# A router's transposes, logits and peak one slot later, in two classes of runs

## The chip, the cores and the metric

The kernel runs on one core of a Trainium2 chip. The metric is the device time of one execution in microseconds (us), from the first to the last instruction with what lies around them. An execution does one whole forward pass over 8 sequences of 512 tokens. TensorE is called PE here, its weight loads PEld, VectorE DVE, ScalarE ACT, GpSimd POOL, and the queue that starts most of the DMAs is SyncE's, SP.

## The reference

Three residual blocks over x of 8 x 512 tokens x 128 channels, fp32: half a mixture-of-experts block, a Mamba-2 style mixer, half a mixture-of-experts block again (the same weights).

```
x = x + 0.5 * ffn(layernorm(x))
x = x + mixer(layernorm(x))
x = x + 0.5 * ffn(layernorm(x))
...
ffn(xf):  probs = softmax(xf @ router_w + router_b)           # 64 experts
          tw, ti = top_k(probs, 8);  tw = tw / sum(tw)
          routed = sum over 64 experts of weight * (silu(xf @ W1 + B1) @ W2 + B2)   # hidden 32 each
          shared = sum over 2 shared experts of (silu(xf @ SW1 + SB1) @ SW2 + SB2)  # hidden 256 each
mixer(u): z, xBC, dt = u @ W_in.T;  xBC = silu(causal conv of 4 taps);  dt = softplus(dt + dt_bias)
          state space scan with 4 heads of 64 channels and 128 states;  y * silu(z), rms norm, @ W_out.T
```

All 64 experts are computed for every token; a weight of zero removes those that were not chosen.

## The kernel before

**Runs and slots.** The mixture-of-experts block of one sequence is a run. There are 16 runs: run (0, b) is the first block of sequence b, run (1, b) the last one. A run has 20 blocks of 128 hidden channels (4 of the shared experts, 16 of the routed ones), and each block is a slot, so the program counts 320 slots, and run r starts at slot 20 r. In slot n PE computes the up projection of block n (`up`, L374 to L376: three fp32r matmuls of 128x512, the high and low halves of the operands), ACT the silu (L542), DVE the product with the gate weights (L691, `gated`), and PE, three slots later, the down projection (L388, two passes) into one accumulator (`LAG = 3`). `up(n)` takes the bank of block n - 3, so it waits for `gated(n - 3)`.

**What is spread over the slots.** Every engine executes one loop over the slots, in order: first its part of the block, then the mixer steps due in that slot, then the router steps due in it, and on PE last the down projection. A mixer of sequence b is anchored at slot 31 + 30 b, and a table MT gives the slot of each of its steps, counted from the anchor. The router of run r prepares that run's normalised rows and gate weights ahead of slot 20 r, and a table ROUTER gives its steps in slots counted from the run's start. The order on an engine is thus the order of the slots and nothing else: no engine overtakes.

**The steps of a router.** `stats`, `moments` (DVE), `rstd` (POOL), `xn` (DVE, L715: four 128x128 tensor_scalar, one for each quarter of the tokens, from SBUF to SBUF), `xnT` (PE L356: four transposes into bank b, and ACT L550: its copy to r_xT, in the same slot), `logits` (PE L407: eight small matmul passes into bank b, and DVE L722: bias added and bank b set free), `peak` (DVE L727: maximum over the experts), `shifted` (POOL L929: peak subtracted), `exp` (ACT L577), `top` (DVE, eight largest), `rest`, `top_probs`, `cwq`, `cwT` and `rows_out` (the weights go to DRAM, and SP reads them back as rows for each block). `xn_hi` is ACT's rounded copy of r_xT (L554) and, in the same slot, POOL's remainder xn_lo (L925), both needed when the run starts.

**Sessions.** Silu and Exp need different tables of ACT. Eight mixers have two sessions each in which ACT leaves Silu: `exp` at anchor + 10 (softplus: Exp and Ln, L585 to L591), and `decays` at anchor + 18 (L594 to L604: the decays from bank b, which PE's `sums`, L455, have filled, and four Exp of 128x512). Where a router's exp falls in the slot of a session it is computed inside it and needs no table of its own.

**Classes.** Run 0 is "first", runs 1, 2 and 15 "alone", and the others have the class r modulo 3. Class 0 (runs 3, 6, 9, 12) has its exp at slots 49, 109, 169, 229, inside a decays session. Class 1 (runs 4, 7, 10, 13) has it at slots 71, 131, 191, 251, inside a softplus session. Class 2 (runs 5, 8, 11, 14) has it at slots 79, 139, 199, 259, in the decays session after that. So the pattern repeats every 60 slots, four times.

**Around class 0.** Seen from run 3 (start 60, mixer of sequence 0, anchor 31): in slot 44 DVE does `gated(44)`, taps of the convolution (L800), an update of x (L743) and then `xn`; POOL makes the segment operands of slots 43, 43, 47 and 48 (`seg_rhs`, L952 and L954, 128x512 each, two for each quarter); in slot 45 and 46 DVE has taps again (the causal convolution, one before the other, from banks d and a), in slots 47 and 48 ACT has the silu of the convolved channels (L629), each waiting for those taps; in slot 49 PE does `sums` into bank b, and then two segment products (L465, L467).

Of the kernel before, what the change touches and what calls it, by code (L numbers as in the profile page):

```python
# [57 lines left out]
             exp=-7, top=-3, rest=-2, top_probs=-4, cwq=-3, cwT=3, rows_out=1),  # L58
    "alone": dict(stats=-19, moments=-17, rstd=-17, xn=-17, xnT=-14, xn_hi=-13, logits=-11, peak=-11, shifted=-8,
             exp=-10, top=-7, rest=-6, top_probs=-7, cwq=-5, cwT=-2),  # L60
    0: dict(stats=-19, moments=-17, rstd=-14, xn=-16, xnT=-14, xn_hi=-6, logits=-13, peak=-13, shifted=-12, exp=-11,
       top=-11, rest=-7, top_probs=-6, cwq=-3, cwT=-1),
    1: dict(stats=-16, moments=-16, rstd=-15, xn=-14, xnT=-12, xn_hi=-11, logits=-11, peak=-11, shifted=-11, exp=-9,
       top=-9, rest=-8, top_probs=-5, cwq=-4, cwT=-4),
    2: dict(stats=-29, moments=-29, rstd=-28, xn=-28, xnT=-25, xn_hi=-11, logits=-23, peak=-23, shifted=-22,
       exp=-21, top=-9, rest=-9, top_probs=-8, cwq=-7, cwT=-5),
# [1013 lines left out]
```

## Time and profile before

| | |
|---|---|
| runs | 758.94, 762.88, 764.84 us, median 762.88 |
| profiled execution, own time | 762.33 us |
| its span | 760.3 us, 10643 instructions |
| busy share | PE 95%, PEld 64%, DVE 65%, ACT 56%, POOL 34% |
| mean granted clock of PE | 0.980 |

The first column of a row of the timeline is its start in us from the start of the span, the second how long it ran (merged with its neighbours of the same kind where "x4" or so says it), then engine, line, operation, tiles and shapes. The brackets at the end say how long the engine had been idle before it and what ended that. A busy PE is modelled: consecutive matmuls overlap in these rows, so that the distance between two starts tells how long PE took, not the second column.

### The profile page before, as it was taken

Reading aid. Unit: us, or ns where it says so; the run is one execution under the profiler, and the core shown is the slowest. Engines: PE = TensorE matmul, PEld = TensorE weight load, DVE = VectorE, ACT = ScalarE, POOL = GpSimd, SP = SyncE. Lnnn points to the kernel's source line nnn. Section 1 sums busy time; section 2 is a strip of 40 time slices with the busy share of each in tenths; the row PEclk is TensorE's granted clock in tenths of the full one; section 3 lists DMA queues with packets and bytes.
Section 4 is the critical chain, followed back from the end, with each engine's and each line's share of the span. In section 5 each row is a group of like instructions: output and inputs, shape, how many; then the busy total and the mean of one; then the engine's idle time right before and its main releaser. Section 6 shows DMA issues by size and latency. Waiting matters only on the chain.

```text
span 760.3 us, 10643 instructions
## 1 busy us (share of the span) xinstructions
PE 721.2 (95%) x3024; PEld 485.7 (64%) x3024; DVE 497.2 (65%) x1273; ACT 422.6 (56%) x737; POOL 257.4 (34%) x412
## 2 busy tenths in 40 slices
PE   6899989998999899989998998999999989999997
PEld 5546656765676567666765775667567756676653
DVE  4256586679486786766766867578768685674432
ACT  4445666566656655754575546645754567444542
POOL 4112053426342353343431534344415252431100
PEclk9999999999999999989999999899999998999999
DMA  7344433232343333332422333434223323344443
GB/s 284 98 137 123 123 87 115 81 97 73 91 108 81 83 84 100 102 90 74 127 65 77 90 103 93 104 71 104 69 77 89 106 86 102 88 109 112 128 138 107
DMA packets 53706, 77.46 MB, mean 102 GB/s; under 512 B 17808, under 2 KB 17936, under 8 KB 53264
## 3 DMA queue, kind: packets, MB, share of 16 engines
q1 hardware_dynamic: 53360, 76.49, 36.6%
q8 instruction: 25, 0.41, 0.2%
q10 hardware_dynamic: 288, 0.29, 0.1%
q14 instruction: 33, 0.27, 0.1%
HBM read 72.51 MB, written 4.19 MB: 101 GB/s over the span
## 4 chain that ended last, share of the span: by engine, by line
PE 76%; ACT 8%; DVE 7%; SPq 3%; DMA 3%; issue 2%; POOL 0%; DVEq 0%; ACTq 0%; POOLq 0%
PE acc_ps L388 29%; PE up_ps L375 8%; PE up_ps L374 8%; PE up_ps L376 8%; PE d_ps L510 4%; DVE r_xn L715 4%; PE b_ps L356 3%; SPq L316 3%; PE acc_ps L392 2%; PE b_ps L407 2%; DMA gates<-gate_rows 2%; DVE hidden L691 2%; PE a_ps L492 1%; PE c_ps L476 1%; PE d_ps L506 1%
## 5 line engine op out<-in xcount | busy, mean ns | idle before, releaser
L388 PE MATMUL acc_ps<-hidden,w 128*128 128x512 f32 x640 | 329.8, 601 | 1.6 <-DVE hidden L691 1.6
L542 ACT ACTIVATE up_ps<-up_ps,small 128x512 f32<-128x512 f32 x256 | 168.1, 662 | 223.3 <-PE up_ps L376 223.0
L691 DVE TENSOR_TENSOR hidden<-up_ps,gates 128x512 f32<-128x512 f32 x256 | 174.0, 686 | 162.4 <-ACT up_ps L542 123.9
L374 PE MATMUL up_ps<-xn_hi,w_hi 128*128 128x512 f32 x320 | 247.1, 772 | 5.2 <-DVE hidden L691 3.3
L375 PE MATMUL up_ps<-xn_lo,w_hi 128*128 128x512 f32 x320 | 128.4, 401 | 0.0
L376 PE MATMUL up_ps<-xn_hi,w_lo 128*128 128x512 f32 x320 | 128.1, 400 | 0.0
L388 PEld LDWEIGHTS acc_ps<-hidden,w 128*128 128x128 f32 x640 | 111.5, 193 | 25.8 <-issue 6.9
L374 PEld LDWEIGHTS up_ps<-xn_hi,w_hi 128*128 128x128 f32 x320 | 61.5, 192 | 85.7 <-issue 61.8
L375 PEld LDWEIGHTS up_ps<-xn_lo,w_hi 128*128 128x128 f32 x320 | 61.7, 193 | 70.9 <-issue 69.7
L376 PEld LDWEIGHTS up_ps<-xn_hi,w_lo 128*128 128x128 f32 x320 | 61.2, 191 | 14.7
L542 ACT ACTIVATE hidden<-up_ps,small 128x512 f32<-128x512 f32 x64 | 43.1, 687 | 26.7 <-PE up_ps L376 25.9
L952 POOL TENSOR_TENSOR seg_hi<-dA_hi,upto 128x512 fp32r<-128x512 f32 x32 | 33.4, 1043 | 24.8 <-DVE dA_lo L790 24.8
L715 DVE TENSOR_SCALAR r_xn<-x_res,r_moments,r_rstd 128x128 f32<-128x128 f32 x64 | 36.4, 629 | 7.0 <-POOL r_rstd L916 6.4
L925 POOL TENSOR_TENSOR xn_lo<-r_xT,xn_hi 128x512 fp32r<-128x512 f32 x16 | 20.7, 1296 | 55.4 <-ACT xn_hi L554 55.4
L966 POOL TENSOR_TENSOR dx_after<-tok,dt_after 128x256 f32<-128x256 f32 x24 | 15.2, 632 | 70.7 <-ACT tok L635 70.7
L834 DVE TENSOR_TENSOR cb_mask<-tok,upto 128x128 f32<-128x128 f32 x32 | 15.8, 493 | 33.9 <-ACT tok L635 33.9
L981 POOL TENSOR_SCALAR mean_sq<-sum_sq 128x1 f32<-128x1 f32 x32 | 7.2, 225 | 85.1 <-ACT square L642 84.8
L800 DVE SCALAR_TENSOR_TENSOR gate_chan<-d_ps,small,gate_chan 128x511 f32<-128x511 f32 (+2 forms) x48 | 35.6, 742 | 0.6
L510 PEld LDWEIGHTS d_ps<-dx,mix 128*128 128x128 f32 x256 | 33.2, 191 | 2.7 <-issue 1.3
L356 PE MATMUL b_ps<-ident,r_xn 128*128 128x128 f32 x64 | 11.2, 304 | 24.1 <-DVE r_xn L715 24.1
L954 POOL TENSOR_TENSOR seg_lo<-dA_lo,upto 128x512 fp32r<-128x512 f32 x32 | 33.4, 1043 | 0.0
L510 PE MATMUL d_ps<-dx,mix 128*128 128x64 f32 x256 | 32.3, 269 | 0.0
(180 smaller groups left out, 1105.8 us busy)
## 6 DMA issues: line engine op xcount, KB each, us to landing
gates<-gate_rows SPq DMA_DIRECT2D x1024, 64.0 KB, 2.1
gate_rows<-weights SPq DMA_DIRECT2D x64, 32.0 KB, 1.7
out_x<-x_res SPq DMA_DIRECT2D x8, 256.0 KB, 2.2
x_res<-in_x SPq DMA_DIRECT2D x1, 1536.0 KB, 14.2
w<-in_w SPq DMA_DIRECT2D x1, 1280.0 KB, 10.5
gate_chan<-in_w SPq DMA_DIRECT2D x1, 1024.0 KB, 7.9
x_res<-in_x SPq DMA_DIRECT2D x2, 256.0 KB, 7.2
seg<-in_win SPq DMA_DIRECT2D x1, 386.0 KB, 11.0
```

The source lines that it names most:

```text
L356: last = nc.tensor.transpose(o[:, t * P:(t + 1) * P], tile, m.ident[:, :])
L374: nc.tensor.matmul(o, wh, m.xn_hi[:, r % 2, :], start=True, stop=False)
L375: nc.tensor.matmul(o, wh, m.xn_lo[:, r % 2, :], start=False, stop=False)
L376: nc.tensor.matmul(o, wl, m.xn_hi[:, r % 2, :], start=False, stop=True).then_inc(s["up_ready"], 1)
L388: nc.tensor.matmul(m.acc_ps[:, :], m.w2[:, k * P:(k + 1) * P], m.hidden[:, n % RING, :], start=k == 0, stop=k == BLOCKS - 1).then_inc(s["d ...
L510: last = nc.tensor.matmul(d_ps[:, h * HD:(h + 1) * HD], m.mix[:, t % 2, h, :], m.dx[:, t % 2, h * HD:(h + 1) * HD], start=True, stop=True)
L542: nc.scalar.activation(o if is_routed(n) else m.hidden[:, n % RING, :], o, ACT.Silu, bias=m.small[:, C_B1 + block_of(n):C_B1 + block_of(n) ...
L691: nc.vector.tensor_tensor(m.hidden[:, n % RING, :], m.up_ps[n % UP_BANKS][:, :], m.gates[:, g % GATE_RING, :], ALU.mult).then_inc(s["gated ...
L715: last = nc.vector.tensor_scalar(m.r_xn[:, p, t, :], x_of(b, t), m.r_moments[:, p, t, 0:1], m.r_rstd[:, p, t:t + 1], ALU.subtract, ALU.mult)
L800: nc.vector.scalar_tensor_tensor(m.chan[:, c, back:], m.bank[bank][:, 0:SEQ - back], m.conv_w[:, c, TAPS - 1 - back:TAPS - back], m.chan[: ...
L952: nc.gpsimd.tensor_tensor(m.seg_hi[:, t, :, :], m.dA_hi[:, t, :].bitcast(F32).unsqueeze(2).to_broadcast([P, NH, P]), upto, ALU.mult)
L954: nc.gpsimd.tensor_tensor(m.seg_lo[:, t, :, :], m.dA_lo[:, t, :].bitcast(F32).unsqueeze(2).to_broadcast([P, NH, P]), upto, ALU.mult).then_ ...
```

## The change

Only the table ROUTER changes. In class 0 `xnT` goes from -14 to -13, `logits` from -13 to -12 and `peak` from -13 to -12; `shifted` stays at -12. In class 1 `xnT` goes from -12 to -11, `xn_hi` from -11 to -10, and `logits`, `peak` and `shifted` from -11 to -10. No instruction is added or removed. The exp of either class stays in its slot, and so do all steps before `xnT` and after `exp`.

```diff
-    0: dict(stats=-19, moments=-17, rstd=-14, xn=-16, xnT=-14, xn_hi=-6, logits=-13, peak=-13, shifted=-12, exp=-11,
+    0: dict(stats=-19, moments=-17, rstd=-14, xn=-16, xnT=-13, xn_hi=-6, logits=-12, peak=-12, shifted=-12, exp=-11,
        top=-11, rest=-7, top_probs=-6, cwq=-3, cwT=-1),
-    1: dict(stats=-16, moments=-16, rstd=-15, xn=-14, xnT=-12, xn_hi=-11, logits=-11, peak=-11, shifted=-11, exp=-9,
+    1: dict(stats=-16, moments=-16, rstd=-15, xn=-14, xnT=-11, xn_hi=-10, logits=-10, peak=-10, shifted=-10, exp=-9,
        top=-9, rest=-8, top_probs=-5, cwq=-4, cwT=-4),
```

## Rows read from the trace of the kernel before

**Rows 1.** Waits of PE, the longest sum: for whom, us, times, longest.

```profile
PE b_ps L356 <- DVE r_xn L715: 24.1, 9, 3.2
```

**Rows 2.** Timeline, run 3 (class 0) from xn to the sums, all engines.

```profile
103.82 3.37 DVE L715 TENSOR_SCALAR r_xn<-x_res,r_moments,r_rstd 128x128 f32<-128x128 f32 x4
104.61 0.40 PE L467 MATMUL c_ps<-seg_lo,after_r 128*128 128x512 f32 x1
106.07 1.04 POOL L954 TENSOR_TENSOR seg_lo<-dA_lo,upto 128x512 fp32r<-128x512 f32 x1
107.11 0.68 DVE L691 TENSOR_TENSOR hidden<-up_ps,gates 128x512 f32<-128x512 f32 x1
107.33 0.63 PE L356 MATMUL b_ps<-ident,r_xn 128*128 128x128 f32 x4 [2.33 <-DVE r_xn L715]
107.71 1.51 DVE L800 SCALAR_TENSOR_TENSOR gate_chan<-d_ps,small,gate_chan 128x510 f32<-128x510 f32 x2
...
110.14 0.62 ACT L629 ACTIVATE gate_chan<-gate_chan 128x512 f32<-128x512 f32 x1
111.83 0.68 DVE L691 TENSOR_TENSOR hidden<-up_ps,gates 128x512 f32<-128x512 f32 x1
112.43 0.41 DVE L722 TENSOR_TENSOR logits<-b_ps,rows 128x256 f32<-128x256 f32 x1
112.88 0.42 DVE L727 TENSOR_REDUCE peak<-logits 128x4 f32<-128x256 f32 x1
113.67 0.69 DVE L691 TENSOR_TENSOR hidden<-up_ps,gates 128x512 f32<-128x512 f32 x1 [0.36 <-ACT up_ps L542]
114.23 0.29 PE L455 MATMUL b_ps<-dA,upto 128*128 128x16 f32 x2
...
116.51 0.41 ACT L577 ACTIVATE probs<-logits 128x256 f32<-128x256 f32 x1
```

**Rows 3.** All r_xn instructions by tile: count, duration ns min/median/max, first and last start, forms.

```profile
L715 DVE TENSOR_SCALAR r_xn<-x_res,r_moments,r_rstd x64: 336/360/1078, 7.4 to 690.6; 128x128 f32<-128x128 f32 x64
```

**Rows 4.** Timeline of PE: two consecutive slots with nothing but up and down projections.

```profile
94.45 0.80 PE L374 MATMUL up_ps<-xn_hi,w_hi 128*128 128x512 f32 x1
96.01 0.79 PE L374 MATMUL up_ps<-xn_hi,w_hi 128*128 128x512 f32 x1
```

**Rows 5.** PE's timeline, run 9; two stretches: busy times of engines, clock, DMA share, GB/s.

```profile
402.11 0.63 PE L356 MATMUL b_ps<-ident,r_xn 128*128 128x128 f32 x4 [2.33 <-DVE r_xn L715]
410.63 0.29 PE L455 MATMUL b_ps<-dA,upto 128*128 128x16 f32 x2
...
403.00:405.00 2.00, 2.00 (x5) 1.19 (x4) 1.96 (x4) 0.43 (x1) 0.00 (x0) 0.50 0.29 102
553.00:555.00 2.00, 2.00 (x5) 1.15 (x4) 1.97 (x4) 0.55 (x1) 0.00 (x0) 0.52 0.29 102
```

**Rows 6.** Timeline, run 4 (class 1), from xn_hi to the end of the softplus session.

```profile
163.03 0.62 ACT L554 ACTIVATE xn_hi<-r_xT 128x512 fp32r<-128x512 f32 x1
163.72 1.30 POOL L925 TENSOR_TENSOR xn_lo<-r_xT,xn_hi 128x512 fp32r<-128x512 f32 x1 [6.79 <-ACT xn_hi L554]
166.15 0.38 ACT L619 ACTIVATE gate_chan<-a_ps 128x256 f32<-128x256 f32 x1
169.39 0.40 ACT L577 ACTIVATE probs<-logits 128x256 f32<-128x256 f32 x1
170.99 0.60 DVE L731 MAX8 top<-probs 128x8 f32<-128x64 f32 x4
```

**Rows 7.** Timeline of PE: xnT and logits of runs 5 and 8 (class 2).

```profile
179.05 0.63 PE L356 MATMUL b_ps<-ident,r_xn 128*128 128x128 f32 x4 [3.16 <-DVE r_xn L715]
184.25 1.00 PE L407 MATMUL b_ps<-small,r_xT 128*128 128x64 f32 x8
325.43 1.09 PE L356 MATMUL b_ps<-ident,r_xn 128*128 128x128 f32 x4 [3.17 <-DVE r_xn L715]
332.67 1.00 PE L407 MATMUL b_ps<-small,r_xT 128*128 128x64 f32 x8
```

## The prediction

> **What bounds the kernel now.** I read the table of busy shares first: PE is busy for 95% of the span, so a change that adds and removes nothing can only win what PE spends idle or at a lower clock. The view of waits says where: nine of PE's waits are for a router's normalised rows, 24.1 us in all [rows 1], where 5% of the span of 760.3 us, 38 us, is all that PE is idle. Then the timeline at each of them. Four are class 0 (runs 3, 6, 9, 12), 2.33 us each; four are class 2, about 3.2 us each [rows 7]; the last is at the kernel's start. Class 1 has none. The change thus touches 4 x 2.33 = 9.3 us of idle PE, and leaves the 12.8 us of class 2 where they are.
>
> The reader should see in [rows 2] why the wait is there. DVE reaches xn at 103.82 and takes 3.37 us for four instructions, 0.84 each, where the median of their kind is 0.36 and the shortest 0.34 [rows 3]. POOL is in a series of segment products all that time, up to 106.07 + 1.04 = 107.11, and DVE's next product starts at 107.11. Then DVE works off what has piled up without a gap: it is idle for the first time before 113.67, for 0.36 us. So PE's wait and DVE's backlog have one cause, and the change moves only PE.
>
> **Class 0, replayed for run 3** [rows 2]. Work keeps its order on each engine, so I move the rows.
> - PE is free at 104.84 (104.61 and the 0.23 us from one such matmul to the next). In slot 46 it now goes on with the down projection of block 43 and the up projection of 47, whose inputs (the products of slots 43 and 44) stand before xn in DVE's order and were done by 103.82. Two such slots start 96.01 - 94.45 = 1.56 us apart [rows 4], so PE reaches the transposes at 106.40. They can't start before 107.33, as r_xn is unchanged: wait 0.93 instead of 2.49 (2.33 in the row, by modelled ends). **Saved so far: 1.56 us.**
> - The copy of the transposes on ACT now comes in slot 47, behind the silu of convolved channels (L629). That waits for DVE's taps, which end at 109.22 (107.71 + 1.51, the work right behind the product at 107.11); 0.62 us of silu and 0.60 of the copy end at about 110.5. Before, PE began the logits at 109.36. Now, after the transposes (0.47), the down projection, the bias product of slot 47 (0.86 each) and up(48) (0.70), it reaches them at 110.2 and waits some 0.4.
> - The logits' addition on DVE moves behind the product of slot 48. DVE's order up to there is the old one and it has no gap to close: the product of slot 47 starts at 111.83, so that of 48 starts at 112.43, where the addition stood, and the addition at 113.03 (a product takes 0.60 from start to start there). It ends at 113.44.
> - PE's `sums` are due in slot 49 and use the same bank b, so they wait for that addition. PE is there at about 113.0 (logits 0.84, down 0.86, up 0.70 after 110.6) and starts at 113.5. Before: 114.23. **Of the 1.56 us, about 0.7 are left.** What is late next is DVE's backlog.
> - Peak ends at 113.9, shifted (0.61) on POOL at 114.6; POOL has no other work there. The session's router exp, at 116.51 before, comes no earlier than 115.4, since ACT's silu of slot 49 and its table load go ahead of it. So the exp doesn't wait, and the session starts about 1.1 us earlier. Behind it PE has no wait in the trace up to class 2: 0.7 us stays won.
>
> The bounds: nothing, if something behind the session gives it back; 1.56, if DVE doesn't hold the sums. I take 0.7, as it is the difference of two rows with only DVE's back-to-back order in between. Four runs: **4 x 0.7 = 2.8 us**.
>
> **The clock in class 0.** All four waits are alike, yet run 9 needs 410.63 - 402.11 = 8.52 us from the transposes to the sums [rows 5], where run 3 needs 114.23 - 107.33 = 6.90 [rows 2]. Behind the wait of run 9 the granted clock is 0.50, which is 1.2 GHz for 2.4; the same behind that of run 12 [rows 5]; run 6 is as run 3. A fall costs 1.62 us. The new waits are 0.9, 0.4 and 0.5 us with work between them; at no idle time as short as these does the trace show a fall. **2 x 1.62 = 3.2 us** gone; the bounds are 0 (both fall all the same) and 3.2.
> The Trainium skill (TensorE: Matmul & The Clock Gate, "What's actually happening") says that the gate watches on its own schedule, which is free against the kernel, so that the same kernel shows another cold count from run to run. The trace agrees as far as equal waits fell differently, 2 of 4. By that rule these 3.2 us are the luck of this execution, and others have from none to four falls to lose, 0 to 6.5 us; the sum would be 2.8 to 9.3 us by it.
>
> **Class 1, run 4** [rows 6]. PE never waits there, and does the same work in another order: no gain. The cost is on the way to the exp, at 169.39. Five steps move by a slot, and xn_hi on ACT and xn_lo on POOL with them; xn_lo goes ahead of shifted on POOL, and the logits' addition and the peak on DVE behind the product of slot 70 (0.68). Worst case, with nothing moved up: ACT's last work of slot 70 ends at 166.15 + 0.38 = 166.53; xn_hi 0.62, to 167.15; xn_lo 1.30, to 168.45; shifted 0.62, to 169.1: 0.3 before the exp. PE in fact has slot 68 0.47 shorter, so silus 69 and 70 come earlier: nearer 168.3, slack 1.1. The peak, some 0.8 us of DVE behind that product, is ready before xn_lo ends. xn_hi delays the silu of slot 71 (at 167.04) by 0.1 at most, covered by PE's lag of three slots. I take 0; from 0 to 0.3 each, so up to 1.2 us lost. No DMA moves: gate weights leave after `cwT`, and SP's order is the same.
>
> **Sum**, against the profiled execution's own 762.33 us: 2.8 + 3.2 = 6.0, so **756.3 us**. That execution stands 0.55 below the median of three, whose spread is 5.9. I forecast 756.3 for the median too, 0.9% below 762.88.
>
> **Rivals.**
> 1. *Class 2 has other luck with the clock.* Run 5 waited 3.16 us and kept its clock: 184.25 - 179.05 = 5.20 us from transposes to logits. Run 8 waited 3.17, lost it, and needed 332.67 - 325.43 = 7.24 [rows 7]; runs 11 and 14 are as run 8. A fall is worth 2.0 us. The change moves their moments by a few us. With one fall fewer than in this profile: 756.3 - 2.0 = 754.3; with none: 750.2; with run 5 falling too: 758.3. For it: the spread of 5.9 us among equal runs. Against: it is no effect of the change. Chance of at least one fewer: 0.22.
> 2. *DVE doesn't hold the sums*, the full 1.56 stays: 762.33 - 4 x 1.56 - 3.2 = 752.9. Against: DVE's gapless rows. 0.06.
> 3. *The clock falls in class 0 in spite of the shorter waits*, as there are three of them within 7 us: in all four, 4 x 1.62 - 2.8 against 2 x 1.62 before: 762.8. For: PE still is idle for about 1.8 of 7 us. Against: no wait in it lasts half as long as the old one. With the milder form that the 0.7 is given back (759.1), 0.15.
> 4. *Slower: the softplus session waits.* Place: ACT's exp at 169.39 in class 1, waiting for shifted behind xn_lo. The silus of slots 72 and 73 stand behind it. Beyond that, the top-8 on DVE (170.99) goes ahead of class 2's xn, for which PE waits already, so each us late comes out at the end in full. It decides from 1.1 us later than I have it for the exp, and 170.99 - 169.79 = 1.2 more for the top-8; to outweigh 6.0 us it takes 1.5 us on top in each of four runs, shifted at about 172.1. At 172.6 it is 762.33 - 6.0 + 4 x 2.0 = 764.3. For: three engines are chained in two slots. Against: the worst case above ends at 169.1. 0.07.
>
> The rest, **0.50, is the forecast**, its own range 754 to 759.
>
> **Numbers.** 1% of 762.88 is 7.6 us, to 755.3: about what a measurement of this kernel tells from no change. Faster by over 1%: a fourth of the forecast's 0.50, most of rival 1 (0.19), rival 2: 0.37. Slower by over 1% is only the far end of rival 4 and disturbances: 0.05. Within: 0.58. The range goes from rival 1 without falls, 750.2, to 762, which leaves out rivals 3 and 4 at their full size.
>
> **What would show it.** Right: PE's waits for r_xn in class 0 are below 1 us; a new wait of PE at the sums, L455, for DVE's logits, about 0.5; transposes to sums 6.1 to 6.3 us in all four runs at clock 1.00; sums 0.7 earlier against run 3's xn; class 2's waits still 3.2. Step 2 is wrong if the copy L550 doesn't stand behind L629; class 1 is wrong if ACT waits for POOL before L577 there. The total is wrong above all if the number of class 2's falls isn't 3.

## The result, and the profile after

The changed kernel takes 753.01 us (median of 5, 752.06 to 754.20), beside 758.94 us for the kernel before (median of 5, 758.18 to 764.84). The ratio is 0.988, with a 95% interval from 0.9844 to 0.9915: faster by about 1.2%. The forecast was 756.3 us and "within 1%" as the likeliest of the three; it came out further down than that. The profiled execution took 754.20 us, with a span of 752.1 us and a mean granted clock of 0.984, beside 760.3 us and 0.980 before: 8.2 us less for 6.0 forecast.

The view of PE's waits, in the columns of [rows 1], has the wait for r_xn cut from 24.1 to 19.2 us and a new one at the sums.

```profile
PE b_ps L356 <- DVE r_xn L715: 19.2, 9, 3.4
PE b_ps L455 <- DVE logits L722: 1.2, 4, 0.3
```

The timeline of the changed kernel, in pieces: run 3 (class 0), which answers to [rows 2]; run 4 (class 1), to [rows 6]; runs 5 and 8 (class 2), to [rows 7]; run 9, to [rows 5].

```profile
104.64 3.37 DVE L715 TENSOR_SCALAR r_xn<-x_res,r_moments,r_rstd 128x128 f32<-128x128 f32 x4
108.15 0.63 PE L356 MATMUL b_ps<-ident,r_xn 128*128 128x128 f32 x4 [0.78 <-DVE r_xn L715]
110.08 0.63 ACT L629 ACTIVATE gate_chan<-gate_chan 128x512 f32<-128x512 f32 x1 [2.00 <-DVE gate_chan L800]
110.61 0.58 ACT L550 ACTIVATE r_xT<-b_ps 128x512 f32<-128x512 f32 x1
111.34 1.08 PE L407 MATMUL b_ps<-small,r_xT 128*128 128x64 f32 x8
113.85 0.41 DVE L722 TENSOR_TENSOR logits<-b_ps,rows 128x256 f32<-128x256 f32 x1
114.32 0.40 PE L455 MATMUL b_ps<-dA,upto 128*128 128x16 f32 x2 [0.30 <-DVE logits L722]
114.73 1.28 ACT L594 ACT_TABLE_LOAD   x1
...
165.52 0.64 ACT L554 ACTIVATE xn_hi<-r_xT 128x512 fp32r<-128x512 f32 x1
166.24 1.29 POOL L925 TENSOR_TENSOR xn_lo<-r_xT,xn_hi 128x512 fp32r<-128x512 f32 x1
167.48 0.62 POOL L929 TENSOR_TENSOR logits<-logits,peak 128x256 f32<-128x256 f32 x1
169.39 0.40 ACT L577 ACTIVATE probs<-logits 128x256 f32<-128x256 f32 x1
...
179.05 0.92 PE L356 MATMUL b_ps<-ident,r_xn 128*128 128x128 f32 x4 [3.29 <-DVE r_xn L715]
185.19 1.00 PE L407 MATMUL b_ps<-small,r_xT 128*128 128x64 f32 x8
...
325.52 0.63 PE L356 MATMUL b_ps<-ident,r_xn 128*128 128x128 f32 x4 [3.29 <-DVE r_xn L715]
331.62 1.00 PE L407 MATMUL b_ps<-small,r_xT 128*128 128x64 f32 x8
...
401.10 0.63 PE L356 MATMUL b_ps<-ident,r_xn 128*128 128x128 f32 x4 [0.77 <-DVE r_xn L715]
407.26 0.40 PE L455 MATMUL b_ps<-dA,upto 128*128 128x16 f32 x2 [0.30 <-DVE logits L722]
```

Up to run 3 this execution is 0.82 us behind the one before (104.64 for 103.82); the kernels are the same up to there, so that is no effect of the change (the granted clock from 20 to 60 us was 0.93 here and 1.00 there). From there on:

| stretch | before | after | won |
|---|---|---|---|
| run 3, xn to sums | 114.23 - 103.82 = 10.41 | 114.32 - 104.64 = 9.68 | 0.73 |
| run 3's xn to run 4's exp | 169.39 - 103.82 = 65.57 | 169.39 - 104.64 = 64.75 | 0.82 |
| run 9, transposes to sums | 410.63 - 402.11 = 8.52 | 407.26 - 401.10 = 6.16 | 2.36 |
| run 5, transposes to logits | 5.20 | 185.19 - 179.05 = 6.14 | -0.94 |
| run 8, transposes to logits | 7.24 | 331.62 - 325.52 = 6.10 | 1.14 |

The transposes start as soon as xn has ended in both kernels, so the rows from xn and those from the transposes can be compared. Class 0 thus brings 0.82, 0.82, 2.44 and 2.43 us, 6.5 in all. Class 2 brings -0.9, 1.1, 1.2 and 1.2, 2.7 in all, without a change of its order. Run 5 lost the clock after the change and had kept it before; runs 8, 11 and 14 lost it in both, but for a shorter time after. The 20 us around run 8's transposes, in the columns of [rows 5], first before, then after the change:

```profile
320.00:340.00 20.00, 16.83 (x63) 11.26 (x61) 15.98 (x33) 10.39 (x18) 11.19 (x16) 0.83 0.30 84
320.00:340.00 20.00, 16.71 (x66) 10.91 (x65) 15.99 (x33) 11.52 (x20) 11.29 (x16) 0.91 0.30 82
```

With 0.8 lost ahead of run 3 and 0.2 at the end that is the 8.2 us.

### The profile page after: what moved, and what is told of

Its sections match the earlier page's. It is cut to its first block, busy times and chain, and to the rows that moved or that the text cites. A ratio compares the mean times of both kernels' runs of the same rounds, so it can differ in the third digit from the quotient of the medians.

```text
span 752.1 us, 10643 instructions
## 1 busy us (share of the span) xinstructions
PE 718.2 (95%) x3024; PEld 483.1 (64%) x3024; DVE 497.5 (66%) x1273; ACT 423.3 (56%) x737; POOL 256.7 (34%) x412
## 4 chain that ended last, share of the span: by engine, by line
PE 76%; DVE 9%; ACT 8%; issue 2%; DMA 2%; SPq 1%; POOL 0%; DVEq 0%; ACTq 0%; POOLq 0%
PE acc_ps L388 30%; PE up_ps L374 8%; PE up_ps L375 8%; PE up_ps L376 8%; PE d_ps L510 4%; DVE r_xn L715 4%; DVE hidden L691 3%; PE b_ps L356 3%; DVE gate_chan L800 2%; ACT up_ps L542 1%; PE a_ps L492 1%; PE c_ps L476 1%; PE d_ps L506 1%; PE a_ps L501 1%; PE acc_ps L392 1%
## 5 line engine op out<-in xcount | busy, mean ns | idle before, releaser
L629 ACT ACTIVATE gate_chan<-gate_chan 128x512 f32<-128x512 f32 x32 | 20.1, 628 | 28.8 <-DVE gate_chan L800 28.7
L929 POOL TENSOR_TENSOR logits<-logits,peak 128x256 f32<-128x256 f32 x16 | 9.8, 615 | 61.4 <-DVE peak L727 61.4
```

## The experiments

**Class 0 or class 1?** One line of the table changed at a time; the lines are those of the diff above.

> Only class 0 (runs 3, 6, 9, 12) is moved by a slot; class 1 stands as before. Theory A (class 0 is the whole gain): PE's waits for r_xn in class 0 fall from 2.33 to 0.78 us, each of the four runs gives 0.8 us between xn and the softplus session behind it, and the time is that of the changed kernel within 1 us, 752 to 754.5. Theory B (class 1's move frees PE and brings part of it): the time lies 2 us or more above that, 755 or more.

> Only class 1 (runs 4, 7, 10, 13) is moved by a slot; class 0 stands as before, with waits of 2.33 us. Theory A: PE has no wait in class 1 and does the same work in another order; start of the softplus table load unchanged to 0.1 us against the run's xn, time as before, ratio 0.998 to 1.002 but for falls of the clock. Theory B: 2 to 3 us faster than before.

Class 0 alone: 752.88 us (6 runs, 752.38 to 753.48), ratio 0.986 [0.982, 0.990]. Class 1 alone: 763.56 us (12 runs, 757.99 to 768.51), ratio 1.001 [0.9975, 1.0046]. Theory A in both: class 0 is all of it. Timelines of run 3, first with class 0 alone, then with class 1 alone:

```profile
107.72 0.63 PE L356 MATMUL b_ps<-ident,r_xn 128*128 128x128 f32 x4 [0.78 <-DVE r_xn L715]
113.89 0.40 PE L455 MATMUL b_ps<-dA,upto 128*128 128x16 f32 x2 [0.29 <-DVE logits L722]
```

```profile
108.01 0.63 PE L356 MATMUL b_ps<-ident,r_xn 128*128 128x128 f32 x4 [2.32 <-DVE r_xn L715]
116.53 0.29 PE L455 MATMUL b_ps<-dA,upto 128*128 128x16 f32 x2
```

The first needs 6.17 us, as the changed kernel does. The second has the old wait and 8.52 us, the long form of [rows 5]: in this execution run 3 fell as well, which it had not in [rows 2].

**The clock.** PE's idle time ahead of r_xn filled with matmuls of no use, the order untouched:

```diff
+FILL = {0: 7, 2: 10}      # e4: {2: 10}
...
             bank_free("b", "xnT", r)
+            if class_of(r) in FILL:
+                for _ in range(FILL[class_of(r)]):
+                    nc.tensor.matmul(b_ps[:, 0:P], m.ones[:, :], m.ones[:, :], start=True, stop=True)
             pe.wait_ge(*done(s["r_xn"], r))
```

> The kernel before, with matmuls of no use (128x128, ones by ones, into bank b, which the transposes overwrite) ahead of PE's wait for r_xn: 7 in class 0 (about 1.5 us of the 2.33), 10 in class 2 (about 2.2 us of the 3.2). Order and data are the old ones, the end of r_xn too. Theory A (half of what the profiles differ by is the clock): no stretch at 0.50 from 60 to 700 us; transposes to sums 6.9 us in all four class 0 runs, transposes to logits about 5.2 in all four of class 2; span 760.3 - 2 x 1.62 - 3 x 2.0 = 751, time about 753, and hardly any spread between runs. Theory B (the clock doesn't matter, as DVE sets the pace behind the waits): as before, 758 or more.

> The changed kernel with 10 such matmuls ahead of the wait in class 2 only. Theory A: the four falls of the clock in class 2 go, 0.9 us each; span 752.1 - 3.7 = 748.4, time about 750.5. Its distance to the kernel before with the same filling is then what the order alone brings: 4 x 0.8 = 3.3 us. Theory B (the change wins by order only, and all of the 8 us between the two profiles): that distance is 6 us or more.

The kernel before with filling: 752.53 us (5 runs, 752.17 to 752.80). The changed kernel with filling: 749.20 us (5 runs, 749.16 to 749.73). Timeline (each added matmul has two records, so seven are x14), and busy times with the granted clock from 60 to 690 us (columns of [rows 5]), of the kernel before with filling:

```profile
105.10 1.72 PE L400 MATMUL b_ps<-ones 128*128 128x128 f32 x14
107.50 0.66 PE L357 MATMUL b_ps<-ident,r_xn 128*128 128x128 f32 x4 [0.67 <-DVE r_xn L719]
...
179.15 0.66 PE L357 MATMUL b_ps<-ident,r_xn 128*128 128x128 f32 x4 [0.85 <-DVE r_xn L719]
184.44 1.00 PE L411 MATMUL b_ps<-small,r_xT 128*128 128x64 f32 x8
...
400.09 0.65 PE L357 MATMUL b_ps<-ident,r_xn 128*128 128x128 f32 x4 [0.66 <-DVE r_xn L719]
407.00 0.29 PE L459 MATMUL b_ps<-dA,upto 128*128 128x16 f32 x2
```

```profile
60.00:690.00 630.00, 621.44 (x2800) 429.75 (x2798) 448.45 (x1138) 368.29 (x655) 238.74 (x374) 1.00 0.35 95
```

PE is held up just as long as before, but it isn't idle, and the clock stays at 1.00: run 9 takes 407.00 - 400.09 = 6.91 us for 8.52, class 2's run 5 184.44 - 179.15 = 5.29. So falls of the clock cost the kernel before 760.70 - 752.53 = 8.2 us (760.70 is its median in the same 17 runs), and the changed one 753.01 - 749.20 = 3.8. The distance between the two filled kernels, 3.3 us, is the order alone, as theory A had it; the other 8.2 - 3.8 = 4.4 us of the change are the clock. The 3.3 is firm, as neither filled kernel spreads over more than 0.7 us. The 4.4 is less so: the medians of the kernel before lie between 758.94 and 762.98 us from one series to another, which by the same sum makes it 2.6 to 6.6.

**Must logits and peak move too?** Class 0 with `xnT=-13`, all else as before.

> The kernel before with only class 0's xnT a slot later; its logits and peak stay, so that transposes and logits fall in the same slot. Theory A (the other steps had to move with it): PE's wait for r_xn falls from 2.33 to 0.8 us, but a new one of 2.5 to 3 us for ACT's copy of the transposes (behind the silu L629) comes at once; transposes to sums about 8 us, the sums 1.2 us later against xn than before in each of four runs, and falls of the clock in class 0 go on: 763 to 770. Theory B (the transposes' slot is what counts, logits and peak may stand anywhere): as the changed kernel, 752 to 755.

768.60 us (10 runs, 767.37 to 770.78), ratio 1.007 [1.0044, 1.0096]: slower than before. Run 3:

```profile
107.86 0.63 PE L356 MATMUL b_ps<-ident,r_xn 128*128 128x128 f32 x4 [0.77 <-DVE r_xn L715]
110.33 0.58 ACT L550 ACTIVATE r_xT<-b_ps 128x512 f32<-128x512 f32 x1
111.05 1.94 PE L407 MATMUL b_ps<-small,r_xT 128*128 128x64 f32 x8 [2.56 <-ACTq L552]
118.65 0.29 PE L455 MATMUL b_ps<-dA,upto 128*128 128x16 f32 x2
```

The wait of 2.33 us is there again one instruction later, for ACT's copy, 2.56 us, and the clock falls behind it (1.94 us for eight small matmuls that take 1.08 in run 3 of the changed kernel). It costs more than I expected: the sums come 118.65 - 107.86 = 10.79 us after the transposes in run 3 and 9.8 in the other three of class 0, for 8. The other steps had to move with the transposes.

**What makes xn slow?** POOL waits for xn before its next segment products; HOLD names, for a mixer and a quarter, the run whose xn goes first.

```diff
+HOLD = {(0, 2): 3, (2, 2): 6, (4, 2): 9, (6, 2): 12, (1, 0): 5, (3, 0): 8, (5, 0): 11, (7, 0): 14}
...
                 pool.wait_ge(*done(s["dA_lo"], b))
+                if (b, t) in HOLD:
+                    pool.wait_ge(*done(s["r_xn"], HOLD[b, t]))
```

> The kernel before; POOL waits for the router's xn on DVE ahead of a segment product: that of the third quarter in class 0, of the first in class 2, so that no segment product runs beside xn. Table as before. Theory A (xn's 3.37 us and PE's waits come from POOL's products beside it): each xn takes 1.45 us; PE's wait for r_xn goes from 2.33 to under 0.6 in class 0 and from 3.2 to 0.8 to 1.5 in class 2; in class 2 the weights' transposes may wait 1 us more for POOL, which is late. No falls of the clock in class 0, few in class 2. Transposes to sums about as before, but from an earlier start: 745 to 752. Theory B (DVE's backlog comes from its own work, xn is slow by itself): xn stays at 3.4 us, PE's waits stay, time 758 or more.

> The changed kernel with the same hold on POOL. Theory A: once xn takes 1.45 us the slot of class 0's transposes hardly matters, as PE has next to nothing to wait for with either table: within 1.5 us of the kernel before with the hold. Theory B (the later slot is a gain of its own, not a way round that wait): 3 us faster than it.

751.22 us with the old table (6 runs), 750.75 us with the new (6 runs, 748.49 to 752.24): half a microsecond apart, theory A. The old table, runs 3 and 5:

```profile
104.39 1.12 DVE L716 TENSOR_SCALAR r_xn<-x_res,r_moments,r_rstd 128x128 f32<-128x128 f32 x4 [0.15 <-DVE x_res L744]
105.65 0.63 PE L357 MATMUL b_ps<-ident,r_xn 128*128 128x128 f32 x4
112.53 0.29 PE L456 MATMUL b_ps<-dA,upto 128*128 128x16 f32 x2
...
174.97 0.63 PE L357 MATMUL b_ps<-ident,r_xn 128*128 128x128 f32 x4 [0.78 <-DVE r_xn L716]
181.12 1.08 PE L357 MATMUL b_ps<-ident,cwq 128*128 128x128 f32 x4 [3.26 <-POOL cwq L941]
```

The new one, run 3:

```profile
104.06 1.12 DVE L716 TENSOR_SCALAR r_xn<-x_res,r_moments,r_rstd 128x128 f32<-128x128 f32 x4
111.94 0.29 PE L456 MATMUL b_ps<-dA,upto 128*128 128x16 f32 x2
```

With POOL held, xn takes 1.12 us for 3.37, and PE doesn't wait in class 0. From xn to the sums it is 8.14 us with the old table and 7.88 with the new, for 10.41 and 9.68: the slow xn was the cause, and moving the transposes is a way round it that gets 0.7 of the 2.3 us that were to be had. In class 2 the hold turned against itself, more than I had allowed for: the wait for xn fell to 0.78, but POOL then made run 4's weights too late, and PE waited 3.26 us for those (1 us was expected). The clock fell behind that wait: its mean from 180 to 190 us was 0.66.

**Is the wait at the transposes the cost, or DVE's backlog?** The changed kernel with class 0's `xn=-15`.

> The changed kernel with class 0's xn a slot later too, behind DVE's products and taps of slot 45, which then run while POOL is busy. Theory A (DVE's backlog holds the sums, not the wait at the transposes): PE's wait for r_xn grows from 0.8 to about 2, but xn takes about 1.8 us for 3.4, DVE is 1.3 us earlier at the product of slot 46, the logits' addition and the sums 0.4 us earlier against the product of slot 44; 751 to 753, plus falls of the clock at the longer wait. Theory B (the wait at the transposes is the cost): 1.2 us slower in each of four runs, 757 or more.

753.32 us (6 runs, 751.47 to 754.13), the time of the changed kernel. Run 3:

```profile
107.44 1.35 DVE L715 TENSOR_SCALAR r_xn<-x_res,r_moments,r_rstd 128x128 f32<-128x128 f32 x4
108.93 0.63 PE L356 MATMUL b_ps<-ident,r_xn 128*128 128x128 f32 x4 [1.55 <-DVE r_xn L715]
113.41 0.41 DVE L722 TENSOR_TENSOR logits<-b_ps,rows 128x256 f32<-128x256 f32 x1
114.27 0.29 PE L455 MATMUL b_ps<-dA,upto 128*128 128x16 f32 x2
```

DVE's product of slot 44 starts at 102.54 in both, and the sums at 114.27 here, at 114.32 in the changed kernel, though PE waits twice as long at the transposes (1.55 for 0.78). So 0.8 us more of waiting there cost nothing, as PE had two waits behind it that now are gone (0.3 us each by the starts of the rows, for ACT's copy and at the sums); theory B falls. Of theory A, DVE's addition did come 0.44 us earlier (113.41 for 113.85). The gain of as much at the sums didn't come: what holds them then is PE's own work behind the later transposes, so that the wait and DVE's backlog weigh about the same here.

**Both causes taken away.** e9 and e10: the hold in class 0 only and filling in class 2, with the old and the new table. e11 and e12: the new table with the segment products of the second quarter four slots later, so that they no longer stand ahead of the weights on POOL; e11 holds POOL in both classes, e12 in class 0 alone and fills class 2 with six matmuls.

```diff
-     taps=[1, 2, 2], conv_silu=4, seg_rhs=[12, 12, 16, 17], seg=[15, 18, 18, 19], ...
+     taps=[1, 2, 2], conv_silu=4, seg_rhs=[12, 16, 16, 17], seg=[15, 18, 18, 19], ...
+HOLD = {(0, 1): 3, (2, 1): 6, (4, 1): 9, (6, 1): 12, (1, 0): 5, (3, 0): 8, (5, 0): 11, (7, 0): 14}   # e12: the first four
```

> The kernel before (old table) with the hold on POOL in class 0 only, and 10 matmuls of no use ahead of class 2's wait. Theory A (the work of POOL beside xn is the cause in class 0, and the clock the rest): xn to sums 8.1 us in class 0 for 10.4, so 2.3 us less than the kernel before with filling alone in each of four runs, 752.5 - 9.1 = 743.4. Theory B (the earlier start of the sums is lost behind the session): 748 or more.

> The same with the table of the changed kernel. Theory A (with xn short, the later slot still brings some 0.3 us a run, as xn to sums was 7.9 us for 8.1): 749.2 - 4 x 1.8 = 742.0, 1 to 1.5 us under the old table with the same hold and filling. Theory B (the slot's 0.8 us are additive): 740.1, 3.3 us under it.

> The changed kernel, with POOL's segment product of the second quarter four slots later in its order, and holds in both classes, so that run 4's weights (cwq) are made ahead of it in class 2. Theory A (the hold failed in class 2 only as it pushed cwq back by two products): PE's wait for cwq falls from 3.3 to about 2, that for r_xn stays at 0.8, class 2's xn takes 1.1: 745 to 748. Theory B (POOL as a whole is too late there): wait for cwq over 3, 749 or more.

> The same later second quarter, but the hold in class 0 only, and 6 matmuls of no use ahead of class 2's wait. In class 2 xn starts beside one segment product, and then has probs and cwq beside it. Theory A (any product of two tensors on POOL holds xn back): xn 2.5 to 3.4 us. Theory B (the 128x512 products alone do): under 2 us and PE's wait with it. Time 741 to 744.

Medians of 4 runs each: 743.87, 743.06, 737.12 and 736.44 us; ratios to the kernel before 0.976, 0.975, 0.968 [0.963, 0.972] and 0.966 [0.962, 0.971]. In e9 and e10 theory A held to 1.1 us: once xn is short the change is worth 0.8 us instead of 3.3. e11 and e12 beat both kernels, e12 by 753.01 - 736.44 = 16.6 us (two series; against the kernel before in its own series, 760.67, it is 24.2). That is 8 us below what I had expected of e11 and 5 below that of e12. Run 5 in e10:

```profile
173.40 3.48 DVE L720 TENSOR_SCALAR r_xn<-x_res,r_moments,r_rstd 128x128 f32<-128x128 f32 x4
```

Run 5 in e11:

```profile
172.61 1.09 DVE L716 TENSOR_SCALAR r_xn<-x_res,r_moments,r_rstd 128x128 f32<-128x128 f32 x4
173.85 0.62 PE L357 MATMUL b_ps<-ident,r_xn 128*128 128x128 f32 x4 [0.90 <-DVE r_xn L716]
178.02 0.63 PE L357 MATMUL b_ps<-ident,cwq 128*128 128x128 f32 x4 [1.28 <-POOL cwq L941]
```

The wait for the weights is 1.28 us, not 2. And in e12, where the rows of single instructions show how xn and POOL take turns:

```profile
172.75 1.04 POOL L961 TENSOR_TENSOR seg_lo<-dA_lo,upto 128x512 fp32r<-128x512 f32 x1
173.06 0.80 DVE L720 TENSOR_SCALAR r_xn<-x_res,r_moments,r_rstd 128x128 f32<-128x128 f32 x1
173.74 0.72 POOL L939 TENSOR_TENSOR probs<-probs,rest 128x256 f32<-128x256 f32 x1
173.79 0.76 DVE L720 TENSOR_SCALAR r_xn<-x_res,r_moments,r_rstd 128x128 f32<-128x128 f32 x1
175.12 0.66 PE L358 MATMUL b_ps<-ident,r_xn 128*128 128x128 f32 x4 [0.38 <-DVE r_xn L720]
```

The first xn starts beside a segment product and ends, at 173.86, just behind it (173.79). The second starts beside probs and ends, at 174.55, just behind that (174.46). Not only the 128x512 segment product but probs too holds xn up, for as long as it runs: theory A's mechanism. The size was nearly B's, xn 2.00 us in all where B had under 2 and A at least 2.5, as probs is short (0.72 us). The 3.48 - 2.00 = 1.48 us that class 2's xn loses in e12 against e10 come out at the end nearly in full: 4 x 1.48 = 5.9 us, of 743.06 - 736.44 = 6.6. From run 5's xn to run 6's it is 248.15 - 173.40 = 74.75 us in e10 and 246.33 - 173.06 = 73.27 in e12, the same 1.48 less. I had set less against them, taking PE's waits of the size left in e7 for what would remain.

## Why the prediction was right or wrong

**The bound and the class.** Right: class 0 alone moved the time (e1, e2), and the work moved in class 1 cost nothing; its shifted ended at 167.48 + 0.62 = 168.10, forecast 168.3, and the exp didn't wait.

**The replay of run 3.** It met each station to about 0.2 us, once the 0.82 us is added by which this execution was behind: the remaining wait (0.93 by starts, 0.78 in the row by modelled ends); ACT's copy behind L629, done at 111.19 (forecast 110.5 + 0.8), with 0.3 us of waiting for it by the starts of PE's rows (0.4 forecast); the logits' addition at 113.85 (113.03 + 0.82); the sums at 114.32 (113.5 + 0.82); the new wait at the sums, 0.30 us for 0.5. The term of the order, 0.7 a run, was a little small: 0.73 at the sums and 0.82 behind the session, 3.3 us in all (e3, e4) for 2.8.

**The cause of the wait.** The prediction read POOL's products beside xn off the rows and went no further. e6 shows that they are the cause, and e9 to e12 what that was worth. No step of the sum rests on it.

**The clock: the step that failed.** In the pair of profiles the term of class 0, "2 x 1.62 = 3.2 us", came as forecast: runs 9 and 12 no longer fall. What failed is the term of class 2, put at nothing: its falls were taken to go on as they were, 2.0 us each, and another number of them was luck. By that count the profile after, with all four runs of class 2 falling where three did, should have taken 758.3 us (rival 1); it took 754.20. The falls had become cheaper, 0.9 us each for 2.0 (transposes to logits 6.1 us for 7.3, with 5.2 where the clock stays), so class 2 brought 2.7 us.

It isn't the luck of one execution. Twice the share by which the mean clock is below 1, times the span, is the time at the low level. Over 41 executions of the kernel before it lay between 21 and 50 us, 36 in the middle, and the time went with it, from 758.4 to 768.8. Over the five of the changed kernel it was 18 to 24 us, and the mean clocks of e1 and e8, six executions each, lie as high. (Part of it is at the start and the end: the filled kernels have 3 to 16 us of it.) Measured by filling, the falls cost 8.2 us before and 3.8 after, so the term is about 4.4 us, more than the upper bound of 3.2 that I had set. Class 2's falls are shorter in the profile of e1 too, and those of e2 are the long ones. Why they are shorter stays open: in e5 they are short, though there the clock falls in class 0 as well, so that it isn't simply one that prolongs the other.

The sum was thus 3.3 + 4.4 = 7.7 us where I had 6.0. The means of the result say the same, 760.66 - 752.92 = 7.7. Its medians are only 758.94 - 753.01 = 5.9 apart; that this is my 6.0 is luck, as the five executions of the kernel before happened to have a low median, and 762.33, from which I subtracted, lay 3.4 us above it.

The Trainium skill's rule that I had set beside it (TensorE: Matmul & The Clock Gate, "What's actually happening"), that the same kernel shows another count from run to run, the runs agree with: the mean clock of the 41 executions of the kernel before went from 0.967 to 0.986. Its sum, 2.8 to 9.3 us, takes in the 7.7. But I used it to call the gain luck, where I should have asked what falls cost on average and what is left of them.

**The chances.** 0.58 for "within 1%" came from a point that lay 1 us on that side of the border, with a clock term read from one execution. In all profiles with the shorter wait and the other steps moved with it (the changed kernel, e1, e4) no fall came in class 0. Rival 1 had the right place, class 2, and the wrong mechanism: not fewer falls, but shorter ones. Rivals 2 to 4 didn't occur: DVE held the sums, no fall came in class 0, and the softplus session never waited.

## What to carry to other kernels

When an engine waits for a slow instruction, look first at why that one is slow: giving the waiting engine something else to do won 3.3 us here (and some 4 more by the clock), taking POOL's products out from beside DVE's xn, making what POOL makes in the order of need and filling the rest of the wait won 16.6 us more (e12, which keeps the changed table). A step moved in a static order needs all that hangs on it moved too (e5), and then the next shared buffer (bank b here) is where the gain is cut. Where waits of PE cost clock, take the clock term from several executions, not from the falls of the one that was profiled; filling the wait with idle matmuls measures it, and brings it in.

## What the runs showed of the hardware

- DVE's tensor_scalar from SBUF to SBUF is held up by a tensor_tensor of two SBUF tensors that runs on POOL: 1.12 us for four alone, 3.37 beside POOL's 1.04 us products, and it ends with the POOL instruction that it ran beside (0.80 and 0.76 us in e12, for 0.34). The Trainium skill (SBUF — State Buffer, "SBUF: two separate sides") describes the pair of ports that the two engines share as a lock held for a whole instruction, on which the other blocks fully. By that rule xn waits for the end of POOL's instruction each time; the trace agrees, with the ends 0.07 and 0.09 us behind those of POOL's. The other half, POOL waiting for DVE, isn't seen here: POOL's products took 1.04 us each beside xn too.
- Equal waits cost unequal clock. A wait of 2.33 us left the clock at 2.4 GHz in runs 3 and 6 of one execution and took it to 1.2 GHz behind runs 9 and 12, and of the same kernel one execution took 758.4 us and another 768.8. No wait of 0.8 us in class 0 had the clock fall behind it, in any of the profiles; in e5 it fell behind the 2.56 us that followed.
